# State-space stage in one block with a spread context projection, and attention prepared in the stage before

## The diff under test

- State-space phase: its three blocks become one. The context's eight pieces get a buffer each and are loaded without waiting; eight of the projection's sixteen parts run ahead of the groups and one with each group. VectorE waits for the six small parameters only, and takes the statistics of the first 8 tiles ahead of the tables. x is normalised by ScalarE (Identity with scale and bias) and no longer by VectorE. Each product has one PSUM bank and no longer two; x^T has four buffers and no longer three; the output product of a group comes one step earlier.
- Attention's key and value buffers and their semaphores live through the phase before as well, where GpSimd clears them and the first loads are issued: both key buffers ahead of the first attention, one ahead of the second. The values of the first two octets are spread there, and the query weights are loaded there.
- The attention phase is one block: the root of the variance is taken for 8 tiles and then for 24, and ScalarE's order in a step is changed. With projection, the scores of a tile come two steps after its transpose and no longer one.
- In retention three weights share the memory of the gate's buffers.

```diff
@@ the state-space phase, one block: ScalarE @@
+                act.wait_ge(S["scalars_loaded"], 16 * 6)
+                nc.scalar.activation(lam[:], log_lam[:], ACT.Exp).then_inc(S["lam_ready"], 1)
+                def normalise(s):
+                    act.wait_ge(S["shift_ready"], 1 if GROUP * s < FIRST else 2)
+                    need(act, S["xnT_in_psum"], s - 1)
+                    for j in range(GROUP):
+                        i = GROUP * s + j
+                        last = nc.scalar.activation(xn[s % 2][:, j, :], g.X[:, i, :], ACT.Identity,
+                                                    bias=shift[:, i:i + 1], scale=g.rstd[:, i:i + 1])
+                    last.then_inc(S["xn_ready"], 1)
...
+                normalise(0)
+                for q in range(2):
+                    projection.scalar(act, q)
+                copy(0)
+                normalise(1)
+                projection.scalar(act, 2)
+                act.wait_ge(S["angles_ready"], 1)
+                nc.scalar.activation(sin[:], ang[:], ACT.Sin)
+                nc.scalar.activation(cos[:], ang_cos[:], ACT.Sin).then_inc(S["sines_ready"], 1)
+                projection.scalar(act, 3)
+                copy(1)
+                for q in range(4, EARLY):
+                    projection.scalar(act, q)
+                normalise(2)
+                for s in range(N):
+                    projection.scalar(act, EARLY + s)
+                    if s + 2 < N:
+                        copy(s + 2)
+                    if s + 3 < N:
+                        normalise(s + 3)
@@ VectorE, the loop over the groups @@
-                    if s + 1 < N:
-                        layernorm(s + 1)
@@ GpSimd, ahead of the loop and behind it @@
+                statistics.power(pool, slice(0, FIRST))
+                setup.clear(pool)
+                pool.wait_ge(statistics.var_ready, 2)
+                statistics.power(pool, slice(FIRST, TILES))
...
+                for j in range(2):
+                    setup.spread_values(pool, j, j)
@@ TensorE, the loop over the groups @@
+                for s in range(N + 1):
+                    if s < N:
+                        projection.tensor(pe, EARLY + s)
+                    if s + 2 < N:
+                        transpose(s + 2)
+                    m = s - 1
+                    if m >= 0:
+                        pe.wait_ge(S["z_cos_ready"], m + 1)
+                        pe.wait_ge(S["z_sin_ready"], m + 1)
+                        need(pe, S["x_updated"], m)
...
                         last.then_inc(S["out_in_psum"], 1)
...
                     if s + 1 < N:
-                        transpose(s + 1)
+                        inputs(s + 1)
@@ what attention needs, cleared and loaded in the phase before @@
+    def clear(self, pool):
+        S = self.S
+        for k in range(self.early):
+            self.clear_keys(pool, k)
+        for k in range(2):
+            pool.memset(self.v_diag[k][:], 0.0).then_inc(S["v_cleared"], 1)
+        pool.memset(self.ones[:], 1.0).then_inc(S["v_cleared"], 1)
+        pool.wait_ge(S["v_cleared"], 3)
+        for k in range(2):
+            for half in range(2):
+                pool.memset(self.v_diag[k][half * SEQ:(half + 1) * SEQ, :, :, half, HEAD:HEAD + 1], 1.0)\
+                    .then_inc(S["ones_set"], 1)
+        pool.wait_ge(S["ones_set"], 4)
@@ retention, GpSimd @@
                 rest_of_rstd(g, pool, S["all_rstd_ready"])
+                pool.wait_ge(S["all_rstd_ready"], 1)
+                setup.clear(pool)
+                for j in range(2):
+                    setup.spread_values(pool, j, j)
                 pool.wait_ge(S["loaded"], 16 * 9)
@@ attention @@
+        LAG = 2 if projected else 1
-        WARM = (16, 12, 8, 6, 6, 6)
+        WARM = (32, 8, 8, 8, 6, 6)
-        row_statistics(g, name, load_first, clear_first, tensor=lambda pe: warm(pe, 32))
+        statistics = RowStatistics(g, name, ctx)
@@ attention, ScalarE: the order in a step is exp, x^T copy, q copy, normalise, prob^T copy @@
+                    s = UNROLL * i + k
+                    m, b = s - LAG - 2, (k - LAG) % 2
                     if live(m, N):
                         act.wait_ge(S["shifted"], m + 1)
                         nc.scalar.activation(prob[b][:], prob[b][:], ACT.Exp, scale=1.0 / math.sqrt(HEAD))\
                             .then_inc(S["exp_ready"], 1)
...
+                    m, b = s - LAG - 2, (k - LAG) % 2
+                    if live(m, N):
+                        act.wait_ge(S["probT_in_psum"], m + 1)
+                        need(act, S["mixed_in_psum"], m - 1)
+                        nc.scalar.activation(probT[b][:], bank_t[:], ACT.Copy).then_inc(S["probT_ready"], 1)
@@ attention, TensorE: with projection the scores lag the transpose by two steps @@
+                    if live(s - 1, N):
+                        pe.wait_ge(S["xnT_ready"], s)
+                        if projected:
+                            need(pe, S["q_ready"], s - 1)
+                    m, b, turn = s - LAG, (k - LAG) % 2, k - LAG
...
+                    if projected and live(s - 1, N):
+                        pe.matmul(bank_x[:, P:2 * P], wq[:], xnT[(k - 1) % 2][:], start=True, stop=True)\
+                            .then_inc(S["q_in_psum"], 1)
```

More of the change, by code:

```diff
@@ L204, in gpsimd @@
         pool.wait_ge(self.var_ready, 1)
[L205 to L207 removed]
+        self.power(pool, slice(0, FIRST))
+        self.power(pool, slice(FIRST, TILES))
     def wait(self, eng, tile):
@@ L244, in ssm_tables @@
         turn, ang, ang_lo, ang_cos = (sb(k, [P, SEQ]) for k in ("turn", "ang", "ang_lo", "ang_cos"))
[L245 to L251, removed]
+        shift = sb("shift", [P, TILES])
+        xn = [sb(f"xn{k}", [P, GROUP, D]) for k in range(2)]
+        xnT = [sb(f"xnT{k}", [D, GT]) for k in range(4)]
+        part_cos = [sb(f"part_cos{k}", [P, GT]) for k in range(2)]
+        part_sin = [sb(f"part_sin{k}", [P, GT]) for k in range(2)]
+        z = [sb(f"z{k}", [P, GT]) for k in range(2)]
+        z_cos = [sb(f"z_cos{k}", [P, GT]) for k in range(2)]
+        z_sin = [sb(f"z_sin{k}", [P, GT]) for k in range(2)]
+        banks = g.banks("ssm", ctx)
+        bank_t, bank_uc, bank_us, bank_o = banks[0:4]
+        folded = [bank_o[:, 0:D], bank_o[:, D:2 * D]]
+        projection = ContextProjection(g, ctx, banks[4:6], banks[6:8])
+        names = ("scalars_loaded", "ident_loaded", "b_loaded", "c_loaded", "lam_ready", "arg_ready", "mag_ready",
+                 "angles_ready", "sines_ready", "sin_set", "c_ready", "fold_done", "step", "u_ready", "w_ready",
+                 "shift_ready", "xn_ready", "xnT_in_psum", "xnT_ready", "inputs_in_psum", "parts_ready", "drive_ready",
+                 "z_ready", "z_cos_ready", "z_sin_ready", "out_in_psum", "bias_added", "x_updated")
+        S = {k: g.sem(f"ssm_{k}") for k in names}
+        x_loaded = [g.sem(f"x_loaded{i}") for i in range(4)]
+        statistics = RowStatistics(g, "ssm", ctx)
+        batch = lambda ap: ap.rearrange("p (b t) -> p b t", t=SEQ)
+        over = lambda ap: ap.unsqueeze(1).to_broadcast([P, GT // SEQ, SEQ])
+        N, EARLY = GROUPS, QUADS - GROUPS
         with nc.Block() as block:
@@ L255, in _, with load_x @@
             def _(sp):
[L256 to L261, removed]
+                def load_x(i):
+                    sp.dma_start(g.X[:, 8 * i:8 * i + 8, :],
+                                 dram["x"].rearrange("(i p) d -> p i d", p=P)[:, 8 * i:8 * i + 8, :])\
+                        .then_inc(x_loaded[i], 16)
+                load_x(0)
+                projection.load_weights(sp)
+                projection.load(sp, 0)
+                for dst, src in ((b_re_im, "ssm_b_re_im"), (b_im_re, "ssm_b_im_re")):
+                    sp.dma_start(dst[:], dram[src]).then_inc(S["b_loaded"], 16)
+                for dst, src in ((c_re_im, "ssm_c_re_im"), (c_im_re, "ssm_c_im_re"), (w_out, "ssm_w_out"),
+                                 (d_col, "L0_attn_D")):
+                    sp.dma_start(dst[:], dram[src]).then_inc(S["c_loaded"], 16)
+                projection.load(sp, 1)
+                for i in range(1, 4):
+                    load_x(i)
+                for j in range(2, OCTS):
+                    projection.load(sp, j)
+                setup.sync(sp)
             @block.scalar
@@ L270, in _ @@
[L270 to L275, removed]
+                    (time_row[:], dram["time_row"]),
@@ L296, in seq, with shifts @@
                     done[0] += 1
-                    ins.then_inc(step, 1)
-                    dve.wait_ge(step, done[0])
-                dve.wait_ge(loaded, 16 * 14)
+                    ins.then_inc(S["step"], 1)
+                    dve.wait_ge(S["step"], done[0])
+                def shifts(part, tiles):
+                    dve.wait_ge(statistics.rstd_ready, part)
+                    dve.scalar_tensor_tensor(out=shift[:, tiles], in0=g.mean[:, tiles], scalar=-1.0,
```

(125 more changed lines are left out.)

472 lines of the change are left out of this document (214 added, 258 removed).

## The program it belongs to

```python
# layer 0: a diagonal complex state-space scan, then attention to the context without projections, then experts
Bu = x_n @ (dt * B).T                    # real and imaginary
s[t] = Lbar * s[t-1] + Bu[t]             # per state, along the 64 tokens
x += (Re(C s) + D * x_n) @ W_out.T + b_out
x += softmax(q k^T / sqrt(8)) v          # 16 heads of 8; q = layernorm(x), k = v = ctx
x += moe0(layernorm(x))                  # top 2 of 8 experts, 2 shared
# layer 1: retention with a gate, then attention with projections, then experts
x += retention(layernorm(x))             # 8 heads, group norm, silu gate
x += softmax((x_n wq + bq)(ctx wk + bk)^T / sqrt(8)) (ctx wv + bv)
x += moe1(layernorm(x))
```

## The kernel as it stood

| | before |
|---|---|
| median of 3 runs | 1369.81 us |
| the profiled execution | 1372.54 us, its span 1370.7 us |
| PE, DVE busy | 1168.1 us (85%), 852.0 us (62%) |
| ACT, POOL busy | 640.9 us (47%), 584.2 us (43%) |
| granted TensorE clock, mean | 0.917 |
| last statistics of the state-space stage, first maximum in the first attention | 119.11 us, 134.01 us |
| last statistics of retention, first maximum in the second attention | 932.10 us, 961.01 us |
| last maximum in the first and in the second attention | 246.1 us, 1085.0 us |
| VectorE's wait for scores between 980 and 1060 us | 14.2 us in 20 tiles |

### Profiler output for the unedited kernel

One profiled execution on the slowest core, in us unless ns is written; L12 is line 12 of the kernel. 1 busy time (PEld: TensorE's weight loads), 2 busy tenths in 40 slices (PEclk: granted clock), 3 DMA queues, 4 the chain that ended last, 5 costly groups with the idle time before them and its releaser, 6 DMA issues. The chain is left out here.

```text
span 1370.7 us, 31685 instructions
## 1 busy us (share of the span) xinstructions
PE 1168.1 (85%) x11577; PEld 975.8 (71%) x11577; DVE 852.0 (62%) x1811; ACT 640.9 (47%) x1125; POOL 584.2 (43%) x604
## 2 busy tenths in 40 slices
PE   6576999799999999279999999984899888999950
PEld 4355666678999966268888888874566678999950
DVE  4396788775222224268888888872687666666751
ACT  3201677442566542055655656640677521456620
POOL 0356232401773077424334344335233212775475
PEclk9799999889999999689999999996999967999985
DMA  4001221410232111200000000000000050233232
GB/s 128 14 1 24 69 50 45 158 65 9 81 90 62 37 50 53 94 1 1 1 0 0 0 0 0 0 1 14 16 18 17 4 207 17 77 84 72 70 107 64
DMA packets 60720, 61.67 MB, mean 45 GB/s; under 512 B 12417, under 2 KB 49793, under 8 KB 60113
## 3 DMA queue, kind: packets, MB, share of 16 engines
q1 hardware_dynamic: 50000, 41.74, 10.2%
q0 software_dynamic: 8864, 18.17, 5.2%
q10 hardware_dynamic: 1760, 0.49, 0.2%
HBM read 42.22 MB, written 16.06 MB: 43 GB/s over the span
## 5 line engine op out<-in xcount | busy, mean ns | idle before, releaser
L1861 PE MATMUL f_bank<-f_xT,f_w_tile 128*128 128x128 f32 x1192 | 159.8, 277 | 0.9 <-DVE f_xT L1705 0.9
L1873 PE MATMUL f_bank<-f_w_down,f_hidden 128*128 x1192 | 159.4, 277 | 1.2 <-ACT f_hidden L1783 1.1
L1524 POOL DMA_INDIRECT f_xn<-f_xn_rows,f_source x149 | 142.9, 959 | 39.9 <-issue 39.2
L1861 PEld LDWEIGHTS f_bank<-f_xT,f_w_tile 128*128 128x128 f32 x1192 | 146.7, 194 | 1.5 <-DVE f_xT L1705 1.3
L1873 PEld LDWEIGHTS f_bank<-f_w_down,f_hidden 128*128 128x128 f32 x1192 | 146.2, 193 | 1.8 <-issue 1.7
L1535 POOL DMA_INDIRECT f_hot_row<-f_slots_y,f_slots x128 | 122.1, 954 | 38.1 <-issue 38.1
L957 POOL TENSOR_TENSOR ret_rstd<-ret_var,ret_minus_half 128x8 f32<-128x8 f32 x32 | 52.7, 1647 | 169.8 <-DVE ret_var L1008 169.8
L752 DVE TENSOR_REDUCE a_top<-a_scores 128x16 f32<-128x1024 f32 x64 | 78.4, 1224 | 55.2 <-PE a_scores L823 55.0
L1771 ACT ACTIVATE f_w_tile<-f_w_up 128x512 f32 x149 | 91.9, 619 | 30.7 <-DVE f_owner L1675 29.6
L716 POOL TENSOR_TENSOR X<-X,a_mixed 128x128 f32<-128x128 f32 x64 | 29.1, 454 | 158.6 <-DVE a_mixed L744 158.1
L1471 DVE SCALAR_TENSOR_TENSOR X<-f_hot_row,f_weights,X 128x128 f32<-128x128 f32 x128 | 37.2, 348 | 92.0 <-DMA f_hot_row<-f_slots_y,f_slots 91.5
(11 more groups left out here) (289 smaller groups left out, 2888.2 us busy)
## 6 DMA issues: line engine op xcount, KB each, us to landing
f_slots_y<-f_y_out SPq DMA_DIRECT2D x73, 128.0 KB, 2.0
a_v_rows<-in_ctx SPq DMA_DIRECT2D x16, 256.0 KB, 3.9
f_xn_rows<-f_xn SPq DMA_DIRECT2D x16, 256.0 KB, 11.2
f_w_up<-in_f_up SPq DMA_DIRECT2D x1, 2560.0 KB, 9.3
f_w_down<-in_f_down SPq DMA_DIRECT2D x1, 2560.0 KB, 16.6
f_xn<-f_xn_rows,f_source POOLq DMA_INDIRECT x149, 2.5
kv_ctxT<-in_ctxT SPq DMA_DIRECT2D x8, 256.0 KB, 2.8
X<-in_x SPq DMA_DIRECT2D x4, 512.0 KB, 9.3
```

The source lines that it names most:

```text
L1524: pool.indirect_dma_start(out=x_in[:, s % RING, :], out_offset=None, in_=xn_rows[:, :], in_offset=bass.IndirectOffsetOnAxis(ap=source[:, s ...
L1861: last = pe.matmul(bank_h[m % 2][:, j * P:(j + 1) * P], w_tile[m % W_RING][:, j * P:(j + 1) * P], xT[m % 2][:], start=True, stop=True)
L1873: last = pe.matmul(bank_y[m % 2][:, 0:D].unsqueeze(1), hidden[m % 2][:, j, :], w_down[:, bass.ds(expert + E0, 1), j, :], start=(j == 0), s ...
```

## Measured

Faster: a run takes 4.1% less time than it did.

| | before | after |
|---|---|---|
| median (4 runs each, side by side) | 1370.85 us | 1316.18 us |
| range of the runs | 1367.13 to 1375.61 | 1313.94 to 1318.71 |
| ratio | | 0.9588, 95% interval 0.9566 to 0.961 |
| span of the profiled execution | 1370.7 us | 1312.7 us |
| mean granted TensorE clock | 0.917 | 0.930 |

A forecast was written before the change was run, and what follows sets the result against it. Serial order, then VectorE and TensorE in turn, was taken to bound the kernel where the change acts. Terms 23 + 4 + 6 + 15 + 7 - 2 = 53 us gave 1317 us, range 1300 to 1337.

The forecast's parts named there:

- The front: State-space stage up to the first input product: it comes at 31 to 34 us instead of 56.05, 23 us less.
- The groups: State-space group loop: normalising leaves VectorE, a projection block joins TensorE; about 0.5 us saved per group, 4 us in all.
- The first attention's start: Last statistics to first maximum of the first attention: clears, key loads and full root leave the wait, gaining 6 us.
- about 8 us: What stays at the first attention's start: statistics, a first root, normalise, transpose, scores, with warming matmuls.
- The second attention's start: Last statistics to first maximum of the second attention: clears, key loads, full root and three weight loads move, gaining 15 us.
- 13 to 14 us: What stays at the second attention's start, with the query projection included.
- The attention loops: Tile loops of both attentions: 6 us from deferred scores in the projected one, perhaps 1 us in the other.
- deferring the scores by a tile should give 0.2 us a tile: Projected attention's loop, idling on copies between transpose and query product: deferred scores gain 6 us in all.
- Retention: Retention's start: 12 us of new clears and spreading nearly fit GpSimd's 14 us free; 0 to 3 us lost.
- strongest rival: First stage's groups serialised by single PSUM banks at lower clock, late second key buffer: 1378 us; chance of slower 0.03.

## Afterwards

### Why the prediction was right, and where its steps missed

**The main cause.** The kernel went from 1370.85 to 1316.18 us because two stretches of preparation, in which one step waited for the other, now run beside other work; between the two traces they give 44.3 of 58.0 us. One is the front of the state-space stage, whose first input product comes at 30.59 us and no longer at 56.05. The other is the start of the second attention, where the clears, sixteen key loads and the query weights were moved into retention: from retention's last statistics to the first maximum 10.1 us instead of 28.9. With the second layer put back alone the kernel took 1340.7 us, which gives 24.5 us to the second layer and 30 us to the first; about 7 of the 24.5 us lie in the last expert stage, whose code did not change. The sum that was forecast, 53 us, was met (54.7), in part by luck: misses in its terms offset each other, and 6.1 us came from that stage, which stood in no term.

**The front, forecast 23 us, measured 25.5.** Right in mechanism. VectorE waits for the small parameters alone and starts its tables at 8.12 us instead of 15.95. Half the projection stays out of the front: with all of it ahead of the groups the kernel took 1326.9 us. The prediction named GpSimd's clears as a limit of the front, without saying how. They stop VectorE: a 64-column product took 6.21 us against 0.25 before. With one of the two large clears left out of the stage it took 2.76 us and the first input product came 3.4 us earlier, but the kernel took 1316.2 us, as with both. The rest of the loss went in an expert stage of unchanged code, so what the clears cost the whole kernel stays open.

**The groups, forecast 4 us, measured 3.3.** The mechanism holds: normalising leaves VectorE, and TensorE, with a projection part added, becomes the limit. The prediction put TensorE's work at 6.6 us a group. In the steady part a group takes 6.44 us, and between 60 and 80 us TensorE is busy for all 20 us, at a granted clock of 1.00, and waits for nothing. But the saving per group was put at about half its size, 0.5 us (7.3 less 6.6 would be 0.7). Before the change a group took 7.55 us and not 7.3, as two scans of VectorE in the timeline of the kernel before show:

```profile
89.20 2.24 DVE L430 TENSOR_TENSOR_SCAN ssm_z<-ssm_decay,ssm_part_cos 128x512 f32<-128x512 f32 x1
...
96.76 2.23 DVE L430 TENSOR_TENSOR_SCAN ssm_z<-ssm_decay,ssm_part_cos 128x512 f32<-128x512 f32 x1
```

So a steady group saves 1.1 us. The total is 3.3 us all the same, because the ends cost more: the first scan comes 4.9 us after the first product (2.7 before), as GpSimd takes the root for tiles 8 to 31 until 34.25 us ahead of its first sum, and the second scan stands 8.52 us behind the first (7.54 before). A good total from two misses is luck. A second limit lies close under the first: without any projection in it a group takes 6.17 us, set by VectorE's products, GpSimd's sum and VectorE's scan, and TensorE then waits 1.1 us in each. Normalising had to leave VectorE: back on it, a group took 7.37 us and the kernel 1325.4.

**The first attention's start, forecast 6 us, measured 3.0.** The term "about 8 us" for what stays was too small: it is 11.9 us. (14.9 us less 8 would be nearly 7, of which 6 were counted.) About 1 us is GpSimd's spreading of the values, which ends at 91.9 us and holds the end of the block. The 32 warming matmuls took 6.61 us (granted clock 0.50 from 92 to 97 us, which is 1.2 GHz of 2.4) and ended 2.9 us after the first normalised tile was ready. In the kernel with the whole projection ahead of the groups the same 32 matmuls ran at a granted clock of 1.00 and took 3.69 us, the spreading ended in time, and the start took 8.1 us. So the steps in "about 8 us" were the right ones, and the term left out the spreading and TensorE's lower clock. With eight warming matmuls and not 32, the part of the start behind the end of the block took 1.1 us less, and the kernel took 1317.8 us: no gain. The scores then ran slower (1.52 against 1.09 us), and the second attention's start grew by 3.4 us.

**The second attention's start, forecast 15 us, measured 18.8.** Right in mechanism, undersized: "13 to 14 us" for what stays was 10.1.

**The attention loops, forecast 7 us, measured 3.1.** The step "deferring the scores by a tile should give 0.2 us a tile" was even small: tiles followed each other at about 3.66 us against 3.97. ScalarE's order in a step changed with it, and no run separates the two. What the prediction left out is that the change made a new wait. ScalarE needs the shifts for tiles 8 to 31 ahead of its ninth step, and VectorE issues them only behind its own first eight steps, which with deferred scores are later; one tile then took 10.31 us. With the shifts issued first and nothing else changed, that tile took 3.87 us, the 32 maxima 114.5 us and not 121.4, and the kernel 1309.1 us. So about 7 us of the gain was given back there.

**Retention, forecast 2 us lost.** From the first attention's last maximum to retention's last statistics the new kernel takes 1.8 us more. The stretch holds an expert stage whose own time differed by up to 6 us between traces, so this is not a measured cost of the clears; GpSimd's preparation ended at 562.8 us, 1.7 us before its first sum was asked for.

**What stood in no term: 6.1 us in the last expert stage,** whose code did not change. The mean granted clock in the first 25 us after the last maximum was this before (windows: us, busy time of each engine, PEclk, DMA share, GB/s):

```profile
core 0: us, PE busy (x) PEld busy (x) DVE busy (x) ACT busy (x) POOL busy (x), PEclk, DMA share, GB/s
1085.00:1097.00 12.00, 7.50 (x115) 6.89 (x116) 5.62 (x16) 3.31 (x4) 3.13 (x8) 0.70 0.01 1
1097.00:1110.00 13.00, 12.43 (x89) 11.87 (x88) 9.14 (x36) 5.62 (x22) 6.58 (x6) 0.76 0.77 279
```

and this after:

```profile
1033.10:1045.10 12.00, 7.53 (x122) 6.96 (x123) 6.14 (x19) 3.37 (x4) 4.07 (x9) 0.82 0.02 2
1045.10:1058.10 13.00, 12.19 (x104) 11.71 (x102) 8.69 (x32) 7.56 (x29) 5.69 (x6) 0.90 0.81 300
```

0.70 and 0.76, against 0.82 and 0.90. The kernel with the second layer put back had 0.70 and 0.76 again, and the long form of the stage (286.6 us). All six kernels with the new second attention had 0.82 to 0.84 in the first stretch. Five of them had 0.88 to 0.90 in the second, and the stage took 279.6 to 282.4 us. In the sixth, with the shifts issued first, the second stretch stood at 0.63 and the stage took 286.5 us. So the short stage goes with the higher clock, and mostly with the new attention; that the change causes it is not shown, and why the sixth differs stays open. Without these 6 us the forecast would have missed its middle by 5 us and still held within its range.

**The way in which it could have failed.** The prediction's strongest rival, 1378 us, had single PSUM banks locking each group into a series at TensorE's lower clock, and a second key buffer that comes late. Neither came: in the steady groups TensorE waits for nothing at a granted clock of 1.00, and the one long tile of the second attention went away with the order of the shifts, the loads as they were. A low clock did show at other places of these stages: from 36 to 42 us (0.72), in the first attention's start (0.50) and behind the wait for the shifts (0.54).

### What to carry to other kernels

Put what a stage needs (clears, table loads, parameters, its first buffers) into the idle engine of the stage before it, and count the wait from the last input of the stage to its first real product: that is what such a move can win. When a pipeline is deferred by a step, go through every value that is handed over once, between peeled steps and the loop, and ask which step of the producer now stands before it; here one misplaced 0.17 us instruction cost 7 us. And an engine that is busy for a whole group and waits for nothing is the limit, but how far one gets by taking work from it depends on the next limit: here a projection part of about 1.65 us less on TensorE shortened the group by 0.27 us, as the ring of VectorE and GpSimd stood right behind.

### What the hardware showed that was not expected

GpSimd's work can stop VectorE. VectorE's tensor_scalar on 128x64 took 6.21 us beside GpSimd's memsets, until the last of several that followed each other without a gap had ended, and 0.25 us in the kernel before, without them. Not every instruction is stopped: VectorE's 128x1 instructions beside the first of these memsets took 0.15 us, as long as before, and the next 128x64 one took 0.23 us beside GpSimd's memsets of 64x64. The Trainium skill, page "SBUF — State Buffer", section "Who interferes with whom", says that a VectorE instruction in a mode that uses both port pairs blocks wholly against a GpSimd instruction that came first; the trace agrees, for the 128x64 product, and shows the block lasting from 13.24 us, in the first of five memsets, to the end of the fifth (19.40 us). Which mode this product ran in, no row shows.

VectorE's scan over 512 columns took 2.27 us when GpSimd's addition of 1.26 us had begun just before it, and 1.20 us when that addition was over. By the same section of the Trainium skill, "A DVE instruction with two SBUF inputs contends with a GpSimd instruction that reads SBUF"; the two durations agree with it, the difference of 1.07 us being nearly the whole addition. So 1.07 us of each 6.44 us group is a wait of this kind, and the scans were as long before the change (2.23 us). What moving GpSimd's addition would bring was not tested; as TensorE waits for nothing in these groups, it may bring nothing.
